# Expert slots of a mixture layer: tables from one-hot products, rows gathered from one side-by-side array

**Profiler page.** The page is one execution under the profiler, slowest core; times in us unless marked ns, Lnnn a source line. Parts: engine busy times, 40 slices in busy tenths (PEclk is TensorE's granted clock), DMA queues, the critical chain, the costliest instruction groups (busy, mean ns, idle before and its releaser), DMA issues. The chain is left out here.

```text
span 1673.7 us, 26152 instructions
## 1 busy us (share of the span) xinstructions
PE 1395.7 (83%) x7423; PEld 862.4 (52%) x7424; DVE 739.8 (44%) x2435; ACT 374.8 (22%) x659; POOL 223.0 (13%) x255
## 2 busy tenths in 40 slices
PE   2566777777799987999998979999997998079996
PEld 0112343443455463555554855555555886079996
DVE  5688888888630073001010441101002777157774
ACT  0011233223200052101011430101102333045552
POOL 1000000000000040000000420000002332534332
PEclk9977777777799998999999989999998999589998
DMA  0011233323311074021022632201207710644551
GB/s 16 10 40 40 67 71 75 72 72 65 81 38 57 23 225 139 0 77 39 0 70 89 182 114 79 78 0 39 70 0 229 213 43 19 203 121 154 174 163 49
DMA packets 136356, 137.83 MB, mean 82 GB/s; under 512 B 11824, under 2 KB 128276, under 8 KB 135145
## 3 DMA queue, kind: packets, MB, share of 16 engines
q1 hardware_dynamic: 131833, 128.53, 26.3%
q0 software_dynamic: 4464, 8.59, 1.6%
HBM read 69.08 MB, written 50.63 MB: 72 GB/s over the span
## 5 line engine op out<-in xcount | busy, mean ns | idle before, releaser
L1020 PE MATMUL banks<-AT,work 128*128 (+2 forms) x3220 | 615.2, 352 | 0.0
L1020 PEld LDWEIGHTS banks<-AT,work 128*128 (+1 forms) x3220 | 313.1, 97 | 300.8 <-issue 0.7
L457 PE MATMUL win_ps<-work 128*128 128x391 f16 x747 | 214.2, 448 | 143.1 <-DVE work L370 142.9
L368 DVE TENSOR_SCALAR work<-work 128x391 f16<-128x391 f16 x747 | 237.3, 318 | 79.5 <-PE win_ps L457 71.9
L734 DVE TENSOR_SCALAR work<-banks,scale 128x446 f32<-128x446 f32 x30 | 20.5, 683 | 514.5 <-PE banks L1026 512.9
L457 PEld LDWEIGHTS win_ps<-work 128*128 128x128 f16 x747 | 82.5, 124 | 268.7 <-DVE work L370 191.9
L370 DVE TENSOR_SCALAR work<-work 128x128 f16<-128x128 f16 x747 | 188.4, 252 | 0.2 <-issue 0.2
L433 ACT ACTIVATE work<-win_ps 128x391 f16<-128x391 f32 x200 | 99.8, 499 | 335.5 <-PE win_ps L457 334.9
L706 POOL TENSOR_TENSOR agg_lo<-work,agg_hi 128x512 fp32r<-128x512 f32 (+3 forms) x75 | 80.9, 1081 | 560.2 <-ACT agg_hi L873 559.5
L858 ACT ACTIVATE work<-banks,scale 128x447 f32<-128x447 f32 (+1 forms) x40 | 25.4, 634 | 534.7 <-PE banks L1026 530.9
L1044 PE MATMUL banks<-w_hi,agg_hi 128*128 128x512 f32 (+1 forms) x250 | 103.2, 413 | 25.8 <-POOL agg_lo L706 25.8
(11 more groups left out here) (198 smaller groups left out, 1470.1 us busy)
## 6 DMA issues: line engine op xcount, KB each, us to landing
AT<-work SPq DMA_DIRECT2D x200, 97.8 KB, 3.3
AT<-in_L_ffn_w SPq DMA_DIRECT2D x16, 1024.0 KB, 6.6
h_dram<-work SPq DMA_DIRECT2D x48, 256.0 KB, 2.4
work<-agg_dram SPq DMA_DIRECT2D x24, 512.0 KB, 4.0
agg_dram<-work SPq DMA_DIRECT2D x40, 223.0 KB, 2.8
work<-h_dram SPq DMA_DIRECT2D x8, 1088.0 KB
agg_dram<-work SPq DMA_DIRECT2D x30, 223.5 KB, 3.7
slots_in<-AT SPq DMA_DIRECT2D x1, 3870.0 KB
```

Source lines behind the costliest of these rows:

```text
L368: dve.tensor_scalar(src_hots[:, ring, g, 0:SC], iota_row[:, 0:SC], low_of[:, bass.ds(first + g, 1)], None, ALU.is_equal)
L457: return pe.matmul(win_ps[:, q % WBUF, 0:SC], dst_hots[:, ring, g, :], src_hots[:, ring, g, 0:SC], start=first, stop=last, skip_group_chec ...
L1020: pe.matmul(banks[:, c, 0:CS[c + 1] - CS[c]], parts[n % 2][:, part, bass.ds(d, 1), :].rearrange("p a f -> p (a f)"), AT[:, bass.ds(d, 1), ...
```

**Old kernel.**

- time, median of three runs: 1676.55 us (1676.38 to 1678.94)
- the profiled execution's own time: 1675.49 us
- its span in the profile: 1673.7 us
- mean granted TensorE clock: 0.905 of full speed
- busy: TensorE / VectorE / ScalarE / GpSimd: 1395.7 / 739.8 / 374.8 / 223.0 us
- layer 3's tiles: about 1281 to 1418 us of the span
- gate, ranks, scatter, load back: about 1418 to 1475 us
- eight experts: about 1475 to 1660 us

**Task.**

```python
x = x + gnn(layernorm(x), edge_index, ...)          # three convolutions, then h @ Wfc + bfc
xn = layernorm(x)
probs = softmax(xn @ gate_w + gate_b)
idx, prb = argmax(probs), max(probs)                 # of each token
pos = (cumsum(one_hot) * one_hot).sum(-1) - 1        # its rank within its expert
kept = pos < C
buf = zeros((E, C, D)).at[idx, where(kept, pos, C)].set(xn, mode="drop")
hmid = relu(einsum("ecd,edf->ecf", buf, w1) + b1)    # E = 8, D = 256, F = 1024
ybuf = einsum("ecf,efd->ecd", hmid, w2) + b2
y = ybuf[idx, minimum(pos, C - 1)] * (prb * kept)
return x + nan_to_num(y)
```

**Change tried.** The scatter into slots_in, its zeroing, and the load back from it are gone. During layer 3, six groups behind the loads, the SyncE queue writes the rows of x2 and of xn2 side by side into one array of 3,125 rows of 2 KB, and x2 into the output. In the experts' block VectorE works out for each token a column (expert and slot tile, 32 of them) and a lane (row in the tile). It makes a one-hot of the column times token number and weight, and a one-hot of the lane. 25 products of the two on TensorE add up to a table of token numbers and one of weights. GpSimd then gathers the 2 KB rows of an expert by that table; the transposes read the half with xn2, and the final sum the half with x2. The diff, cut to its core:

```diff
...
+                def save_rows(g):
+                    a, b = g * LT, min(NT, (g + 1) * LT)
+                    sp.wait_ge(xn_set, b)
+                    full = min(b, NT - 1)
+                    for dram, lo, tiles, done in ((t["rows_dram"], 0, x2, t["rows_saved"]),
+                                                  (t["rows_dram"], D, xn2, t["rows_saved"]),
+                                                  (io["out"], 0, x2, t["x_shown"])):
+                        if full > a:
+                            sp.dma_start(dram[a * P:full * P, lo:lo + D].rearrange("(t p) d -> p t d", p=P),
+                                         tiles[:, a:full, 0:D]).then_inc(done, 16)
+                        if b == NT:
+                            sp.dma_start(dram[full * P:N, lo:lo + D], tiles[0:LAST, full, 0:D]).then_inc(done, 16)
                 for g in range(NG + 3):
+                    if layer == 2 and g >= SAVE_LAG:
+                        save_rows(g - SAVE_LAG)
                     if 0 < g < NG:
...
-                    if layer == 2 and g == 7:
-                        sp.wait_ge(zeros_set, 1)
-                        full = SLOTS // P * P
-                        sp.dma_start(t["slots_in"][0:full, :].rearrange("(a p) d -> p a d", p=P),
-                                     zeros.rearrange("p (a d) -> p a d", a=1).to_broadcast([P, SLOTS // P, ROW])
-                                     ).then_inc(slots_blank, 16)
-                        sp.dma_start(t["slots_in"][full:SLOTS, :], zeros[0:SLOTS - full, :]).then_inc(slots_blank, 16)
...
-            sp.wait_ge(slots_blank, 32)
+                if layer == 2:
+                    for g in range(NG - SAVE_LAG + 3, NG):
+                        save_rows(g)
...
+        after_xn = xn2.rearrange("p t d -> p (t d)")
+        slot_rows_in = after_xn[:, 0:4 * ST * D].rearrange("p (n s d) -> p n s d", n=2, s=ST)
+        out_rows = after_xn[:, 4 * ST * D:6 * ST * D].rearrange("p (n s d) -> p n s d", n=2, s=ST)
...
-            def load_slots(e):
-                if e >= 2:
-                    sp.wait_ge(out_rows_set, ST * (e - 1))
-                sp.dma_start(xs[e % 2][:, 0:ST - 1, :], whole(slots_in, e, "full")).then_inc(xs_landed[e % 2], 16)
-                sp.dma_start(xs[e % 2][0:slot_rows(ST - 1), ST - 1, :],
-                             whole(slots_in, e, "rest")).then_inc(xs_landed[e % 2], 16)
-            for dram, done in ((x2_dram, x_saved), (io["out"], x_shown)):
-                sp.dma_start(dram[0:(NT - 1) * P, :].rearrange("(t p) d -> p t d", p=P),
-                             x2[:, 0:NT - 1, :]).then_inc(done, 16)
-                sp.dma_start(dram[(NT - 1) * P:N, :], x2[0:LAST, NT - 1, :]).then_inc(done, 16)
-            sp.wait_ge(scattered, 16 * NT)
-            load_slots(0)
-            load_slots(1)
...
-            pool.wait_ge(target_set, 4)
-            for tile in range(NT):
-                m = rows(tile)
-                pool.indirect_dma_start(
-                    out=slots_in[:, :], out_offset=bass.IndirectOffsetOnAxis(ap=scatter_idx[0:m, tile:tile + 1], axis=0),
-                    in_=xn2[0:m, tile, :], in_offset=None, bounds_check=SLOTS - 1, oob_is_err=False,
-                ).then_inc(scattered, 16)
-            pool.wait_ge(scattered, 16 * NT)
-            pool.memset(x_rows, 0.0).then_inc(x_rows_blank, 1)
+            pool.wait_ge(t["rows_saved"], 16 * 2 * (NG + (LT > 1 and NT % LT == 0)))
+            pool.memset(slot_rows_in, 0.0).then_inc(rows_blank, 1)
             def fetch(e):
-                pool.wait_ge(token_idx_set, e + 1)
                 if e >= 2:
                     pool.wait_ge(out_rows_set, ST * (e - 1))
                 for s in range(ST):
                     m = slot_rows(s)
                     pool.indirect_dma_start(
-                        out=x_rows[0:m, e % 2, s, :], out_offset=None, in_=x2_dram[:, :],
-                        in_offset=bass.IndirectOffsetOnAxis(ap=token_idx[0:m, e % 2, s:s + 1], axis=0),
+                        out=slot_rows_in[0:m, e % 2, s, :], out_offset=None, in_=rows_dram[:, :],
+                        in_offset=bass.IndirectOffsetOnAxis(ap=slot_token[0:m, e * ST + s:e * ST + s + 1], axis=0),
                         bounds_check=N - 1, oob_is_err=False,
-                    ).then_inc(x_rows_in[e % 2], 16)
-            pool.wait_ge(x_rows_blank, 1)
-            pool.wait_ge(x_saved, 32)
+                    ).then_inc(rows_in[e % 2], 16)
+            pool.wait_ge(rows_blank, 1)
+            pool.wait_ge(slots_set, 1)
             fetch(0)
-            pool.wait_ge(x_shown, 32)
+            pool.wait_ge(t["x_shown"], 16 * (NG + (LT > 1 and NT % LT == 0)))
             for e in range(NE):
...
             dve.tensor_tensor(weight[:, :], prob[:, :], kept, ALU.mult)
+            then(dve.tensor_scalar(part, pos, P + 0.5, None, ALU.is_gt))
+            for s in range(2, ST):
+                then(dve.scalar_tensor_tensor(out=part, in0=pos, scalar=s * P + 0.5, in1=part, op0=ALU.is_gt,
+                                              op1=ALU.add))
+            dve.scalar_tensor_tensor(out=column, in0=idx8, scalar=float(ST), in1=part, op0=ALU.mult, op1=ALU.add)
+            then(dve.scalar_tensor_tensor(out=lane, in0=part, scalar=-float(P), in1=pos, op0=ALU.mult, op1=ALU.add))
+            dve.tensor_tensor(in_column, columns.rearrange("p (o c) -> p o c", o=1).to_broadcast([P, NT, NE * ST]),
+                              column.rearrange("p (t o) -> p t o", o=1).to_broadcast([P, NT, NE * ST]), ALU.is_equal)
+            then(dve.tensor_tensor(lane, lane, kept, ALU.mult))
+            for n, value in enumerate((token, weight[:, :])):
+                dve.tensor_tensor(column_values[:, :, n, :], in_column,
+                                  value.rearrange("p (t o) -> p t o", o=1).to_broadcast([P, NT, NE * ST]),
+                                  ALU.mult).then_inc(values_set, 1)
+            for tile in range(NT):
+                dve.tensor_scalar(lane_hots[:, tile, :], lanes, lane[:, tile:tile + 1], None,
+                                  ALU.is_equal).then_inc(lanes_set, 1)
             then(dve.tensor_scalar(pos, pos, float(C), 1.0, ALU.min, ALU.max))
             then(dve.tensor_scalar(place, idx8, float(C), float(SLOTS - 1), ALU.mult, ALU.add))
             then(dve.tensor_tensor(place, place, pos, ALU.add))
-            then(dve.tensor_tensor(target, place, token, ALU.subtract))
-            then(dve.tensor_tensor(target, target, kept, ALU.mult))
-            then(dve.tensor_tensor(target, target, token, ALU.add))
-            dve.tensor_scalar(xn2[:, :, D], token, float(1 - SLOTS), None, ALU.add).then_inc(target_set, 1)
-            dve.tensor_copy(xn2[:, :, D + 1], weight[:, :]).then_inc(target_set, 1)
-            dve.tensor_scalar(gather_idx[:, :], place, float(SLOTS - 1), None, ALU.min).then_inc(target_set, 1)
-            dve.tensor_copy(scatter_idx[:, :], target).then_inc(target_set, 1)
+            dve.tensor_scalar(gather_idx[:, :], place, float(SLOTS - 1), None, ALU.min)
+            dve.wait_ge(slots_found, 1)
+            then(dve.tensor_scalar(slot_empty[:, :], banks[:, 6, 0:NE * ST], 0.0, float(N + 1), ALU.is_equal, ALU.mult))
+            dve.scalar_tensor_tensor(out=slot_token[:, :], in0=banks[:, 6, 0:NE * ST], scalar=-1.0,
+                                     in1=slot_empty[:, :], op0=ALU.add, op1=ALU.add).then_inc(slots_set, 1)
+            dve.tensor_copy(slot_weight[:, :], banks[:, 6, NE * ST:2 * NE * ST]).then_inc(slots_set, 1)
...
-            def tokens_of(e):
-                def then_slot(ins):
-                    slot_steps[0] += 1
-                    ins.then_inc(slot_step, 1)
-                    dve.wait_ge(slot_step, slot_steps[0])
-                dve.wait_ge(xs_landed[e % 2], 32 * (e // 2 + 1))
-                if e >= 2:
-                    dve.wait_ge(out_rows_out, 16 * ST * (e - 1))
-                then_slot(dve.tensor_scalar(filled[:, :], xs[e % 2][:, :, D], 0.0, None, ALU.is_gt))
-                then_slot(dve.scalar_tensor_tensor(out=slot_token[:, :], in0=xs[e % 2][:, :, D], scalar=-1.0,
-                                                   in1=nobody[:, :], op0=ALU.add, op1=ALU.subtract))
-                then_slot(dve.tensor_tensor(slot_token[:, :], slot_token[:, :], filled[:, :], ALU.mult))
-                dve.tensor_tensor(token_idx[:, e % 2, :], slot_token[:, :], nobody[:, :], ALU.add).then_inc(token_idx_set, 1)
-                dve.wait_ge(token_idx_set, e + 1)
...
+                                             scalar=slot_weight[0:m, e * ST + s:e * ST + s + 1],
+                                             in1=slot_rows_in[0:m, e % 2, s, 0:D],
...
+            pe.wait_ge(values_set, 2)
+            for tile in range(NT):
+                pe.wait_ge(lanes_set, tile + 1)
+                mm = pe.matmul(banks[:, 6, 0:2 * NE * ST], lane_hots[:, tile, :],
```

(80 more changed lines are left out.)

**After the run.** Change in run time: -0.78%.

The changed kernel takes 1663.44 us (median of 4 runs, 1662.36 to 1665.51) beside 1676.59 us for the kernel before, a ratio of 0.9922 with a 95% interval of 0.9909 to 0.9936, which lies below 1: about 13 us less, where 20.5 us were forecast.

What follows compares the result with a forecast made beforehand. A chain of small waits between the last graph layer and the first expert, not an engine's throughput, sets the end. First product 23.3 us earlier, 3 us lost in the expert loop: 1676.5 - 23.3 + 3 = 1656 us, range 1647 to 1665.

Steps and rivals of the forecast that it cites:

- The failed term: Between ranks and first gather: 25 one-hots with 25 float products behind them, at the transposes' 0.24 us, about 7 us.
- the small steps: After the ranks are read: small DVE steps to each token's lane, estimated at 2.2 us.
- the three wide ones: Before the one-hot products: three operations on 800 elements, by 0.37 us for 200, about 3.8 us.
- 0.4 for the table: Behind the one-hot products, before the first gather: the table itself, 0.5 us.
- GpSimd's start: Between the table and the first gather: GpSimd needs 0.9 us to start.
- The gathers: Before the first expert: issues 1.37 us apart, the fourth at 1445.4 us, landing in about 3.2 us.
- Layer 3 hides the saves: In layer 3: the bulk saves move there, and TensorE is expected to hide them.
- The expert loop: Transposes for expert e+2 wait for gathers behind e's stores: 0 to 1.5 us for each of six, 3 in all.
- The strongest way to the other side: Expert loop: 2 KB gathers behind the stores stall six experts 4.5 us each, taking back 27 us: 1680 us; slower 0.03.

**Why the prediction held in direction and range, and where its sum was 7 us off.**

**The main cause of the gain.** 25 indirect scatters, issued one by one on GpSimd, mostly 1.28 us apart, stood between the gate and the first expert, with a load back behind them: 41.26 us from the first scatter to the first transposes. The change puts four gathers in their place, and the same stretch takes 7.45 us, 33.81 us less. 28.5 us of that are issues (32.98 us from the first start to the last before, 4.50 us after), the rest is the quicker landing and the load back that is gone. Making the table that steers the gathers costs 14.62 us of it, and the expert loop 4.46 us. Leaving 12 of the 25 scatters out of the kernel before shortened the stretch by 18.4 us, 15.4 us of it the issues' spacing. Moving the saves into layer 3 without touching the scatters changed nothing (ratio 0.9998, 0.9989 to 1.0007).

**The main cause of the miss.** The forecast put the table at 14.45 us from the ranks to the first gather; it took 18.38 us. The failed term is the 25 one-hot products with their one-hots, sized at about 7 us and measured at 11.36 us (1433.87 to 1445.23 us). It was sized by the transposes before the change, 0.24 us each. But a product of 32-bit floats with 64 columns runs as two instructions, 0.22 us each: 10.90 us for 50. The low clock was not what the forecast missed. The products ran at a granted clock of 0.50, the 1.2 GHz level, behind 6.1 us of idle time; but so did the transposes that gave the 0.24 us, behind 45 us of it, though the forecast does not say so (busy time of the kernel before by stretch, the clock third from the right):

```profile
1471.80:1473.80 2.00, 1.90 (x8) 1.53 (x8) 0.79 (x5) 0.58 (x2) 0.24 (x1) 0.50 1.07 356
```

What it missed is the second instruction of each product. Two runs show that either cure is enough. In 16-bit floats the products are 25 instructions and take 4.91 us at the same clock. In 32-bit floats with filler products on TensorE up to their start, whose results nobody reads, they stay 50 instructions, run at 1.00, the 2.4 GHz level, and take 5.77 us. The other terms of the table were nearer: 2.68 us for the small steps instead of 2.2 (0.6 us of it in one step that stood still while GpSimd set the gather buffer to zero), 2.93 for the three wide ones instead of 3.8, 0.4 for the table instead of 0.5, 1.0 for GpSimd's start instead of 0.9.

**The gathers.** Three issues of 1.37 us and a landing of 3.2 us, 7.3 us in sum, were forecast; 7.45 us were measured. That the sum is so close is partly luck: the issues took 4.50 us instead of 4.11 (1.90 us to the second gather, then 1.30 twice) and the landing 2.95 instead of 3.2. The spacing of issues on GpSimd before the change did give their time after it within 10%.

**Layer 3 hides the saves.** This was forecast and held: from the first tile's products to the ranks both kernels need 151.08 us. The saves' place matters all the same, because the table now ends too early to hide them: with the saves put back behind layer 3 the first products came 5.9 us later, counted from the ranks, and the kernel took 1667.14 us.

**The expert loop.** The forecast counted 10.7 us for gathers against 10.71 us of products that cover them, took 3 us for six experts, and gave 0 to 1.5 us each. 4.46 us were lost: 2.8 us in three waits, about 0.9 us because four sets of transposes that had to wait for gathers take 1.06 us instead of 0.84, and 0.66 us in the first expert's products, which is within what these vary by between kernels. The mechanism was right: the gathers took 11.6 us for the third expert, not 10.7, so the products no longer covered them. With the gathers issued ahead of the last store the loss fell to 1.0 us, 0.67 us of it in the first expert's products, and with a third buffer to nothing (184.78 us beside 184.87 before the change).

**What was in no term.** The profiled execution reached layer 3's first product 1.41 us later than the one before did, ahead of anything the change adds to that layer; in the profiled executions of the experiments that product began anywhere from 1275.5 to 1279.3 us, and at 1276.8 us in the kernel before with half of its scatters left out, whose code is the same up to there. It is scatter between executions, not a cost of the change. The three misses, 3.9 us in the table, 1.5 in the loop and 1.4 of scatter, with 0.3 us in the gathers and the tail, make the 7 us between forecast and measurement.

**The strongest way to the other side**, 1680 us because gathers come late in the loop, needed each of six experts to wait 4.5 us; three waited, about 0.9 us each.

**What to carry to other kernels.**

When many small indirect transfers stand in a row on GpSimd, count them and multiply by the spacing of their issues: turning 25 into 4 gave 28.5 of the 33.8 us, and the traffic beside them did not matter here. A chain of small products put on TensorE in their place is to be sized by the number of instructions that its number format takes, at the clock that its idle time leaves it; the pace of one neighbour's instruction gives only the second. Gathers for the next round belong ahead of the stores of this one in a shared queue, or need a third buffer.

**What the runs showed of the hardware that was not expected.**

- A 25-element step on VectorE stood still until GpSimd's blanking of a buffer (setting it to zero) had ended: 0.78 us beside a blanking of 3.51 us, 2.45 us beside one of 5.22 us, 0.18 us where the blanking came later. With filler products ahead of the ranks, where the step began earlier against a blanking of 3.51 us, it took 1.8 us (three runs). The two steps ahead of it, one of them with two tensors as operands, ran beside the same blanking in their usual 0.36 to 0.37 us. The Trainium skill, page "SBUF — State Buffer", section "SBUF: two separate sides", describes a pair of ports that GpSimd shares with some VectorE operations and calls it "an exclusive lock, not a bandwidth split"; the trace agrees, with the step ending 0.03 to 0.04 us behind the blanking in every run in which the two met.
- The same 50 product instructions kept a granted clock of 1.00 when TensorE had idled 0.25 us before them, and fell from 1.00 to 0.50 while they ran when it had idled 3.2 us.
- In both runs with fillers during the first gathers, the last of these landed 4.5 us after its start (1449.11 to 1453.64 us in one) instead of 2.9 to 3.2 us in the runs without them (5.3 us where the saves came late and the output was still being stored). What delays it is not shown.
